# Second attention of a two-layer Macaron network: folded queries, norms from Gram forms, steps of one head

## The chip, the cores and the metric

The kernel runs on one core of a Trainium2 chip. The metric is the device time of one execution in microseconds (us). TensorE multiplies, VectorE, ScalarE and GpSimd (POOL in the rows) work elementwise, and SP issues most of the DMAs. The program writes out every instruction and every semaphore by hand, so each engine works through its own list in order.

## The reference

The input is 8 sequences of 256 tokens with 256 features. It passes six sublayers, each with a layernorm ahead of it and a residual sum behind it: a feed-forward with 4-bit weights (twice), an attention with grouped keys between them, a mixture of 32 experts with two shared ones (twice), and between these the second attention, which the change concerns. Its core:

```python
q = _rmsnorm(x @ wq.T + bq, gq).reshape(B, L, H, D)      # norm over all 16 heads together
k = _rmsnorm(x @ wk.T + bk, gk).reshape(B, L, H, D)
v = (x @ wv.T + bv).reshape(B, L, H, D)
q_all = jnp.stack([q] + [jnp.roll(q, c, axis=-1) for c in CHANNEL_SHIFTS], axis=0)
scores = jnp.einsum('cblhd,bslhd->blhsc', q_all, k_sh) * scale
mixed = jnp.einsum('blhsc,c->blhs', scores, w_mix[0])
attn = jax.nn.softmax(mixed, axis=-1)                    # 16 shifted keys per query
out = jnp.einsum('blhs,bslhd->blhd', attn, v_sh).reshape(B, L, H * D)
return out @ wo.T + bo
```

The rolled queries, mixed by `w_mix`, are one circulant matrix applied to each head's query. The 16 shifts of keys are a mask on the 256 x 256 scores of a sequence.

## The kernel before, in words

Tokens lie along the columns in four chunks of 512 (two sequences each), features on the 128 partitions in two halves. Where a product must be exact, both factors are split into a high part in fp32r and the low rest, and three fp32r products replace one (`product`: high by high, high by low, low by high).

`dequantise_and_normalise` (from line 103) is the first stage. In eight units SP loads codes and broadcasts scales, VectorE cuts bits (`take_bits`) and makes values (`take_values`), ScalarE makes signs and stores, GpSimd multiplies signs by scales (L242). Between them runs the first layernorm over four chunks: means on TensorE (L152), centring on VectorE, squares on ScalarE, variances on TensorE (L162, 16 records of one column a chunk), root, a diagonal (L296), spread (L170), scaling.

`layernorm` (from line 340) does the same for the later sublayers. `feed_forward` (from line 473) takes 16 tiles of weights through gate, up and down. Beside the last three of its four chunks it also splits 48 pieces of the experts' weights into high and low parts (`expert_high`, `expert_low`), one piece a tile, and SP stores them in DRAM for the expert stages. It runs twice: 96 pieces.

`attention` (from line 1279) serves both attentions; `mix` chooses the second. For each chunk of the second one:

- `query_key` projects queries and keys of 16 heads with 12 fp32r products of 512 columns each (L1366 to L1368). ScalarE adds biases and squares both (L1658 to L1661), VectorE sums squares over the heads (L1820, L1821) and casts weights. All queries and keys of the chunk stay in SBUF.
- The sums become inverse norms over tokens: single-column products (L1589), root, reciprocal, diagonal, spread (L1594).
- Then the heads go by in pairs (`step`). The plain fp32 circulant product makes a query (L1501), VectorE scales query and key (L1827, L1830), scores are four plain fp32 products of 256 columns (L1535). VectorE masks, takes the maxima and, behind ScalarE's exponentials (L1711), normalises (L1855, L1859, L1870). TensorE transposes the probabilities (L1549), ScalarE copies them out (L1703), and the context is eight records of plain fp32 (L1564). The context is split (L1720, L1877) and projected out with three-fold products. Values of a pair are projected in two halves of 12 products of 256 columns. GpSimd makes the low parts of the weights (L1439).

The order on TensorE in a step of the second attention is written out by hand:

```python
scores(c, *nxt)
if mix and b == 0:
    values(c, m, 1, proj)
turn_probs(c, m, b)
project_out(c, *prev, ...)
queries(c, m + 1, b)
context(c, m, b)
if mix and b == 1 and last == 0:
    values(c, m + 1, 0, proj)
```

The first attention (`mix` false) already uses three-fold products for scores and context, with the low part of the transposed probabilities made by VectorE (L1839).

## Time and profile before

| What | us |
|---|---|
| median of 3 runs (3043.82 to 3050.99) | 3049.17 |
| the profiled execution | 3036.03 |
| its span, first to last instruction | 3034.2 |
| first attention with its layernorm | about 360 to 934 |
| second attention | 1733.7 to 2542.7 |

Busy shares of the span are 90% for TensorE, 59% for VectorE, 50% for ScalarE and 24% for GpSimd. In the rows, a line gives start, busy time, engine, source line, operation, the tile written and those read, and the number of instructions merged. A bracket holds the idle time ahead of it and what ended that. PE is TensorE and DVE is VectorE. Ends of matmuls are modelled, so two starts tell more of their pace than a busy time does. A plain fp32 matmul stands there as two records.

### The profile page before, as it was taken

The page shows a single profiled execution, that of the slowest core. Times are in us where ns is not written, and L with a number is a line of the kernel's source. Part 1 is how long each engine was busy: PE and PEld are TensorE (multiplying, and loading weights), DVE is VectorE, ACT ScalarE, POOL GpSimd, SP SyncE. Part 2 cuts the span into 40 slices and gives each one's busy share as a digit, 9 for nine tenths or more (in the row PEclk, how much of TensorE's full clock was granted, in tenths as well). Part 3 has the DMA queues.
Part 4 walks back from the last instruction along what each step waited for, and adds up shares of the span by engine and source line. Part 5 has one row for each costly group of instructions (what it writes and reads, how often), then busy time and mean ns, then how long its engine had stood idle before and what let it go on. Part 6 is the DMA issues. An engine that isn't in the chain of part 4 may idle for free. (4 is left out here: it accounts for less than half of the span.)

```text
span 3034.2 us, 47566 instructions
## 1 busy us (share of the span) xinstructions
PE 2734.2 (90%) x13056; PEld 2178.9 (72%) x13056; DVE 1782.3 (59%) x2679; ACT 1506.4 (50%) x3107; POOL 737.0 (24%) x607
## 2 busy tenths in 40 slices
PE   3799978989897999889999789989899898899998
PEld 2688757777775888568777568768677685677776
DVE  7345457777684455555555547657566575645554
ACT  2444357667674444333333366666656664333333
POOL 3500023122223200003343231221312211033433
PEclk6899989999998999889999989999999998999999
DMA  5345411011011355257777421110211110477777
GB/s 169 116 162 187 142 43 37 28 33 35 26 38 45 111 192 192 93 151 241 246 241 242 132 59 33 48 44 29 60 32 38 55 28 18 138 238 239 241 241 227
DMA packets 206755, 354.39 MB, mean 117 GB/s; under 512 B 23080, under 2 KB 52264, under 8 KB 206376
## 3 DMA queue, kind: packets, MB, share of 16 engines
q1 hardware_dynamic: 203144, 345.17, 36.4%
q10 hardware_dynamic: 3552, 8.49, 0.8%
q8 instruction: 30, 0.49, 0.1%
q14 instruction: 29, 0.24, 0.0%
HBM read 294.33 MB, written 59.24 MB: 117 GB/s over the span
## 5 line engine op out<-in xcount | busy, mean ns | idle before, releaser
L765 POOL TENSOR_TENSOR acted_f<-acted_f,w_all_f 128x512 f32<-128x512 f32 x222 | 288.2, 1298 | 603.5 <-ACT acted_f L842 589.3
L1711 ACT ACTIVATE probs_a<-probs_a,minus_peak_a 128x256 f32<-128x256 f32 (+1 forms) x512 | 239.2, 470 | 31.9 <-DVE minus_peak_a L1859 31.9
L1439 POOL TENSOR_TENSOR wi_low_a<-w_in_a,wi_high_a 128x256 fp32r<-128x256 f32 (+1 forms) x98 | 98.7, 1008 | 529.7 <-ACT wi_high_a L1680 529.7
L636 DVE TENSOR_TENSOR prod_f<-acted_f,banks 128x512 f32<-128x512 f32 x128 | 88.0, 687 | 235.7 <-ACT acted_f L603 235.7
L1439 POOL TENSOR_TENSOR wo_low_a<-w_out_a,wo_high_a 128x256 fp32r<-128x256 f32 x128 | 120.7, 943 | 351.5 <-ACT wo_high_a L1685 351.5
L881 DVE TENSOR_TENSOR h_tail_f<-prod_f,h_tail_f 48x512 fp32r<-48x512 f32 x111 | 142.7, 1286 | 85.9 <-ACT h_tail_f L850 85.9
L848 ACT ACTIVATE h_high_f<-prod_f 128x512 fp32r<-128x512 f32 x111 | 70.1, 632 | 241.6 <-DVE prod_f L871 235.5
L1870 DVE TENSOR_TENSOR probs_a<-probs_a,inverse_a 128x512 f32<-128x512 f32 (+1 forms) x256 | 180.8, 747 | 4.4
L786 PE MATMUL banks<-xn_low_f,gu_f 128*128 128x512 f32 (+1 forms) x444 | 174.6, 393 | 0.0
L785 PE MATMUL banks<-xn_high_f,gu_f 128*128 128x512 f32 (+1 forms) x444 | 174.5, 393 | 0.0
L787 PE MATMUL banks<-xn_high_f,gu_f 128*128 128x512 f32 (+1 forms) x444 | 173.4, 390 | 0.0
L873 DVE TENSOR_TENSOR prod_f<-acted_f,banks 48x512 f32<-48x512 f32 x111 | 76.7, 691 | 156.1 <-POOL acted_f L765 155.9
L1855 DVE TENSOR_TENSOR probs_a<-banks,mask_a 128x768 f32<-128x768 f32 (+1 forms) x128 | 139.6, 1091 | 43.4 <-PE banks L1535 32.7
L842 ACT ACTIVATE acted_f<-bank 128x512 f32<-128x512 f32 x111 | 66.4, 598 | 186.8 <-PE bank L787 186.8
L554 PE MATMUL banks<-xn_high_f,gu_high_f 128*128 (+1 forms) x384 | 150.5, 392 | 0.0
L555 PE MATMUL banks<-xn_low_f,gu_high_f 128*128 (+1 forms) x384 | 150.3, 392 | 0.0
L556 PE MATMUL banks<-xn_high_f,gu_low_f 128*128 (+1 forms) x384 | 150.3, 391 | 0.0
L1859 DVE TENSOR_REDUCE minus_peak_a<-probs_a 128x2 f32<-128x512 f32 (+1 forms) x256 | 146.7, 615 | 4.4
L1549 PE MATMUL banks<-ident,probs_a 128*128 128x128 f32 x896 | 121.6, 276 | 18.9 <-DVE probs_a L1870 18.9
L1549 PEld LDWEIGHTS banks<-ident,probs_a 128*128 128x128 f32 x896 | 104.6, 142 | 33.5 <-DVE probs_a L1870 23.5
L1535 PE MATMUL banks<-kT_a,qT_a 128*128 128x256 f32 x512 | 121.3, 380 | 5.6 <-DVE probs_a L1855 5.6
L1564 PEld LDWEIGHTS bank<-pT_a,vs_a 128*128 128x128 f32 x512 | 96.1, 190 | 40.6 <-issue 25.0
(328 smaller groups left out, 8024.3 us busy)
## 6 DMA issues: line engine op xcount, KB each, us to landing
gu_f<-expert_split SPq DMA_DIRECT2D x333, 256.0 KB, 3.0
dn_f<-expert_split SPq DMA_DIRECT2D x222, 256.0 KB, 3.6
expert_split<-ex_split_f SPq DMA_DIRECT2D x96, 512.0 KB, 3.0
w_all_f<-combine_rows SPq DMA_DIRECT2D x111, 256.0 KB, 3.8
ex_raw_f<-in_ffn_raw SPq DMA_DIRECT2D x96, 256.0 KB, 3.4
w_out_a<-in_attn_o SPq DMA_DIRECT2D x128, 128.0 KB, 2.1
w_qk_a<-in_attn_qk SPq DMA_DIRECT2D x64, 256.0 KB, 2.6
gu_sh_f<-expert_split SPq DMA_DIRECT2D x48, 256.0 KB, 2.9
```

The costliest lines, as they stand in the source:

```text
L554: nc.tensor.matmul(out[:], gu_high[:, t, w], k.xn_high[:, kt, cols], start=kt == 0, stop=False)
L555: nc.tensor.matmul(out[:], gu_high[:, t, w], k.xn_low[:, kt, cols], start=False, stop=False)
L556: last = nc.tensor.matmul(out[:], gu_low[:, t, w], k.xn_high[:, kt, cols], start=False, stop=kt == KT - 1)
L765: nc.gpsimd.tensor_tensor(acted[i][z].unsqueeze(1), acted[i][z].unsqueeze(1), w_all[z, bass.ds(n & 1, 1)], ALU.mult).then_inc(weighted[i], 1)
L785: nc.tensor.matmul(out[0:m, :], w, k.xn_high[:, kt, cols], start=kt == 0, stop=False)
L786: nc.tensor.matmul(out[0:m, :], w, k.xn_low[:, kt, cols], start=False, stop=False)
L787: last = nc.tensor.matmul(out[0:m, :], w_low, k.xn_high[:, kt, cols], start=False, stop=kt == KT - 1)
L1439: nc.gpsimd.tensor_tensor(low, raw, high.bitcast(F32), ALU.subtract).then_inc(done, 1)
L1549: last = nc.tensor.transpose(t_ps[:, s, to:to + P], probs[b][:, s, key:key + P], k.ident[:])
L1711: last = nc.scalar.activation(row, row, ACT.Exp, bias=minus_peak[b][:, i, s:s + 1], accum_out=total[b][:, i, s:s + 1])
L1859: last = nc.vector.tensor_reduce(minus_peak[b][:, i], probs[b][:, :, AT[i]:AT[i] + SEEN[i]], AX_X, ALU.max, negate=True)
L1870: last = nc.vector.tensor_tensor(rows, rows, inverse[b][:, i].unsqueeze(2).to_broadcast([P, 2, SEEN[i]]), ALU.mult)
```

## The change

**In the first stage** the weights of the second attention are folded once. For each of 16 heads TensorE computes, in plain fp32, the query weights behind circulant and gains (`M`, so that the folded query of a head is `M` times x and can meet the bare normed key), and two Gram forms, the sums over heads of Wq Wq^T and Wk Wk^T. ScalarE takes the results out of PSUM, splits `M` into high and low with VectorE, and SP stores it. Variance and spread get one PSUM bank each instead of two. The orders become:

```diff
+                def fold_head(h):
+                    g, j, bank = h // PER, h % PER, m_bank[h % 2]
+                    pe.wait_ge(head_in[g % 2], 16 * (g // 2 + 1))
...
+                    for side in range(2):
+                        for kt in range(KT):
+                            w = head_w[:, g % 2, j, side, kt * P:(kt + 1) * P]
+                            nc.tensor.matmul(form_bank[side][:, kt * HID:HID + kt * P], w, head_w[:, g % 2, j, side, kt * P:],
+                                             start=h == 0 and kt == 0, stop=h == HEADS - 1 and kt == KT - 1)
+                            if side == 0:
+                                at = kt * (P + 1)
+                                nc.tensor.matmul(bank[:, at:at + P + 1], w, circ_g[:, h], start=True, stop=True)
...
                 for c in range(NCH):
                     sum_var(c)
+                    fold_head(4 * c)
                     spread_rstd(c)
                     if c + 2 < NCH:
                         sum_mean(c + 2)
+                    for h in range(4 * c + 1, 4 * c + 4):
+                        fold_head(h)
...
                     signs(c + 2)
+                    if c >= 1:
+                        split_high(c - 1)
+                    for h in range(4 * c, 4 * c + 4):
+                        take_head(h)
                 store(NCH)
...
                 take_values(0)
+                make_circ()
+                for h in range(8):
+                    make_circ_g(h)
                 for c in range(NCH):
                     make_diag(c)
...
+                    if c < 2:
+                        for h in range(4 * c + 8, 4 * c + 12):
+                            make_circ_g(h)
+                    if c >= 1:
+                        split_low(c - 1)
```

SP issues, ahead of the first scales, the heads' weights (4 heads, 1 MB, at a time), the shift matrices and the key gains broadcast to all partitions; further heads at units 2, 4 and 6; stores of `M` from unit 5 on, ahead of that unit's scales. ScalarE's last split and six copies of the forms stand between the last stores.

**In the feed-forward stages** key and value weights of the second attention join the experts' pieces: 52 pieces a run. The additional four are split beside tiles 12 to 15 of the first chunk (`SPLIT_FROM`), and SP begins their loads after 15 of the 16 weight tiles.

**The second attention** is a new function, `near_attention`. A first block makes the norms of all four chunks from the forms: |Wx|^2 is x times the form times x.

```diff
+                    for side in range(2):
...
+                            for o in range(KT):
+                                out = k.bank[2 * side + o][:]
+                                for kt in range(o + 1):
...
+                                    nc.tensor.matmul(out, hi, x_high[c % 2][:, kt], start=kt == 0, stop=False)
+                                    nc.tensor.matmul(out, hi, x_low[c % 2][:, kt], start=False, stop=False)
+                                    last = nc.tensor.matmul(out, lo, x_high[c % 2][:, kt], start=False, stop=kt == o)
...
+                    forms(0)
+                    for c in range(NCH):
+                        norms(c)
+                        if c + 1 < NCH:
+                            forms(c + 1)
+                        spread_norms(c)
```

Here VectorE multiplies the forms' output by x, GpSimd adds the two halves, `norms` sums them over the partitions with single-column products, and root, reciprocal and (for keys) diagonal and spread follow. The query's norm is later applied as the exponential's scale and to the maxima.

A second block goes through the heads singly. Keys and folded queries of head h + 2 and half of the values of a pair are projected in step h; scores and context become three-fold fp32r products; normalising goes from VectorE to GpSimd. There is no projection phase ahead of the heads. The orders of one step:

```diff
+                def step(c, m, b):                       # TensorE
+                    h = 4 * m + b
+                    if ahead(m, b, 1):
+                        scores(c, h + 1, (b + 1) % 2)
+                    if ahead(m, b, 2):
+                        keys(c, h + 2)
+                        values(c, h + 2, b % 2)
+                    turn_probs(c, h, b % 2)
+                    if ahead(m, b, 2):
+                        queries(c, h + 2)
+                    if not (isinstance(h, int) and h == 0):
+                        project_out(c, h - 1, first=isinstance(h, int) and h == 1)
+                    context(c, h, b, ahead(m, b, 2))
...
+                def step(c, m, b):                       # ScalarE
...
+                        take_context(c, h - 1)
+                        out_weights_high(c, h - 1)
...
+                        take_keys(c, h + 2, b % 2)
+                        take_values(c, h + 2, (b // 2 + 1) % 2, b % 2)
+                    take_turned(c, h)
+                    if ahead(m, b, 2):
+                        take_queries(c, h + 2, b % 2)
+                    if ahead(m, b, 1):
+                        exponentials(c, h + 1, (b + 1) % 2)
...
+                def step(c, m, b):                       # VectorE
...
+                    invert(c, h, b % 2)
...
+                        context_low(c, h - 1)
...
+                        mask_scores(c, h + 1, (b + 1) % 2)
...
+                        scale_keys(c, h + 2)
...
+                        take_peaks(c, h + 1, (b + 1) % 2)
...
+                        keys_low(c, h + 2, b % 2)
+                        values_low(c, h + 2, (b // 2 + 1) % 2, b % 2)
+                    turned_low(c, h)
...
+                        queries_low(c, h + 2, b % 2)
...
+                def step(c, m, b):                       # GpSimd
+                    h = 4 * m + b
+                    normalise(c, h, b % 2)
+                    if not (isinstance(h, int) and h == 0):
+                        out_weights_low(c, h - 1)
```

Keys and queries share one PSUM bank, values and contexts another. SP loads keys', values' and folded weights already split (they need no work on chip), and raw output weights, which ScalarE and GpSimd split as before. At a chunk's start ScalarE makes the high and GpSimd the low half of the input, behind the last step's work. `macaron` clears one more group of semaphores, with its barrier, ahead of the experts.

## Rows read from the trace of the kernel before

**Rows 1.** Windows by stage: length, busy PE, PEld, DVE, ACT, POOL, clock, DMA, GB/s.

```profile
0.00:25.00 25.00, 9.97 (x26) 5.26 (x27) 13.07 (x24) 5.57 (x5) 7.22 (x6) 0.85 0.78 222
25.00:50.00 25.00, 14.77 (x46) 7.30 (x44) 24.03 (x34) 10.26 (x10) 10.03 (x3) 0.64 0.51 164
...
1733.70:1747.50 13.80, 0.01 (x1) 0.01 (x1) 2.97 (x8) 2.86 (x3) 3.62 (x3) 0.50 0.32 85
1747.50:1796.00 48.50, 48.49 (x192) 36.22 (x192) 23.31 (x43) 36.33 (x60) 19.32 (x15) 0.96 0.30 81
1796.00:1811.30 15.30, 8.02 (x22) 4.96 (x22) 3.88 (x6) 7.49 (x11) 1.26 (x1) 0.67 0.12 35
1811.30:1946.80 135.50, 128.70 (x705) 107.69 (x704) 95.44 (x144) 82.97 (x215) 24.63 (x25) 1.00 0.09 29
1946.80:2542.70 595.90, 549.96 (x2749) 441.98 (x2747) 377.69 (x590) 379.92 (x857) 134.72 (x122) 0.97 0.14 41
```

**Rows 2.** Timeline, VectorE, one pair of heads in the second attention.

```profile
2248.39 1.23 DVE L1855 TENSOR_TENSOR probs_a<-banks,mask_a 128x1024 f32<-128x1024 f32 x1 [1.12 <-PE banks L1535]
2249.65 1.28 DVE L1859 TENSOR_REDUCE minus_peak_a<-probs_a 128x2 f32<-128x512 f32 x2
...
2255.60 0.75 DVE L1877 SCALAR_TENSOR_TENSOR oT_low_a<-bank,vec_a,oT_high_a 128x512 fp32r<-128x512 f32 x1
...
2264.36 1.23 DVE L1855 TENSOR_TENSOR probs_a<-banks,mask_a 128x1024 f32<-128x1024 f32 x1 [1.14 <-PE banks L1535]
```

**Rows 3.** Timeline, TensorE, one head and values.

```profile
2270.40 1.89 PE L1535 MATMUL banks<-kT_a,qT_a 128*128 128x256 f32 x8
2272.13 1.04 PE L1549 MATMUL banks<-ident,probs_a 128*128 128x128 f32 x8
2272.92 0.48 PE L1366 MATMUL bank<-oT_high_a,wo_high_a 128*128 128x512 f32 x1
2273.24 0.40 PE L1367 MATMUL bank<-oT_low_a,wo_high_a 128*128 128x512 f32 x1
2273.47 0.39 PE L1368 MATMUL bank<-oT_high_a,wo_low_a 128*128 128x512 f32 x1
...
2277.09 0.28 PE L1367 MATMUL bank<-wi_low_a,xc_high_a 128*128 128x256 f32 x1
2277.21 0.28 PE L1368 MATMUL bank<-wi_high_a,xc_low_a 128*128 128x256 f32 x1
```

**Rows 4.** Timeline, ScalarE, the same pair.

```profile
2273.20 1.03 ACT L1703 ACTIVATE pT_a<-banks 128x1024 f32<-128x1024 f32 x1 [0.99 <-PE banks L1549]
...
2274.90 0.51 ACT L1711 ACTIVATE probs_a<-probs_a,minus_peak_a 128x256 f32<-128x256 f32 x1 [0.37 <-DVE minus_peak_a L1859]
```

**Rows 5.** GpSimd's costliest group on the page: count, busy us, mean ns, idle before.

```profile
L765 POOL TENSOR_TENSOR acted_f<-acted_f,w_all_f 128x512 f32<-128x512 f32 x222 | 288.2, 1298 | 603.5 <-ACT acted_f L842 589.3
```

**Rows 6.** Timeline, TensorE, first attention: the context of one step.

```profile
479.99 0.39 PE L1366 MATMUL bank<-pT_high_a,vs_a 128*128 128x256 f32 x1 [0.50 <-DVE pT_low_a L1839]
```

**Rows 7.** Timeline, VectorE and GpSimd in the layernorm ahead of the experts.

```profile
1257.62 2.57 DVE L444 TENSOR_TENSOR diag_f<-ident,rstd_f 128x512 f32<-128x512 f32 x1
...
1257.30 2.34 POOL L366 TENSOR_TENSOR xn_low_f<-scaled_f,xn_high_f 128x1024 fp32r<-128x1024 f32 x1 [2.85 <-ACT xn_high_f L429]
```

**Rows 8.** Timeline of the first stage: TensorE, GpSimd, VectorE, the next stage's load.

```profile
14.52 1.84 PE L162 MATMUL bank<-mean_mat,square_dq 128*128 128x1 f32 x16
...
49.93 3.57 PE L162 MATMUL banks<-mean_mat,square_dq 128*128 128x1 f32 x16 [4.48 <-ACT square_dq L204]
...
13.76 3.42 POOL L242 TENSOR_TENSOR dq_signed_scale<-dq_sign,dq_scale 128x1536 f32<-128x1536 f32 x1 [13.32 <-DMA dq_scale<-in_ffn_scales]
...
18.91 3.64 DVE L275 SCALAR_TENSOR_TENSOR dq_done<-dq_bits,dq_signed_scale 128x256 f32<-128x256 f32 x1
...
22.67 0.69 DVE L296 TENSOR_TENSOR diag_dq<-ident,rstd_dq 128x512 f32<-128x512 f32 x1
...
87.92 1.28 ACT L590 ACT_TABLE_LOAD   x1 [10.39 <-PEq L67]
```

More of the change, by code:

```diff
@@ L38 @@
 PIECE, PIECES = 256, 5
-SPLIT_STEPS = 2 * (NCH - 1) * T0
+FORM = HID + P
+SPLIT_FROM = 12
+SPLIT_STEPS = 2 * (NCH * T0 - SPLIT_FROM)
+K_AT, V_AT, M_AT = 170, 186, 2 * SPLIT_STEPS
 PAIRS_AT, FIRST_AT = (SHARED // MI + NE) * NCH, (SHARED // MI + NE) * NCH + NCH
@@ L100, with dequantise_and_normalise @@
 CODE_AT, CODE_SCALE = 22, 2.0 ** 126
-def dequantise_and_normalise(nc, k, packed, scales, w_out, x_t, ident, router):
+def dequantise_and_normalise(nc, k, packed, scales, w_out, x_t, ident, router, a, folded, squares, smalls):
     units, NT = T0 // 2, CH // P
@@ L138, in _ @@
                         load_codes(u + 1)
+                    if u in (2, 4, 6):
+                        load_heads(u // 2)
+                    if u >= 5:
+                        store_folded(u - 5)
                     if u >= 2:
@@ L229, in _ @@
                 store(NCH + 2)
+                split_high(NCH - 1)
+                for side in range(2):
+                    for at, z, factor in ((0, P, 1.0), (P, P, 2.0), (2 * P, P, 1.0)):
+                        last = nc.scalar.activation(form_out[:, side, at:at + z], form_bank[side][:, at:at + z], ACT.Copy,
+                                                    scale=factor)
+                    last.then_inc(forms_taken, 1)
                 store(NCH + 3)
+                act.wait_ge(forms_taken, 2)
+                act.dma_start(squares, form_out[:]).then_inc(forms_stored, 16)
+                act.dma_start(smalls, small_out[:]).then_inc(forms_stored, 16)
+                act.wait_ge(forms_stored, 32)
                 for b in range(2):
@@ L506, in _, with load_weights @@
                 k.prime(sp, ex_stored, by=16)
-                for t in range(T0):
-                    b, before = t % 2, pairs * run + t // 2
+                def load_weights(t):
+                    b = t % 2
                     if t >= 2:
@@ L523, in expert_store, with pass_on @@
                     sp.dma_start(expert_split[per_run * run + s], ex_split[b][:].bitcast(F32)).then_inc(ex_stored[b], 16)
-                expert_load(0)
-                expert_load(1)
-                for s in range(per_run):
+                def pass_on(s):
                     expert_store(s)
@@ L530, in _ @@
                         expert_load(s + 2)
+                ahead = SPLIT_FROM + 3
+                for t in range(ahead):
+                    load_weights(t)
+                expert_load(0)
+                expert_load(1)
+                for t in range(ahead, T0):
+                    load_weights(t)
+                    pass_on(t - ahead)
+                for s in range(T0 - ahead, per_run):
+                    pass_on(s)
                 for b in range(2):
@@ L609, in h_high_part, with expert_high @@
                     nc.scalar.activation(h_high[b][:], prod[b][:], ACT.Copy).then_inc(h_high_done[b], 1)
-                def expert_high(c, t):
-                    b, before = t % 2, (per_run * run + T0 * (c - 1)) // 2 + t // 2
+                def expert_high(c, t, later=0):
+                    b, before = t % 2, T0 // 2 * c + (per_run * run + T0 * later + t - SPLIT_FROM) // 2
                     act.wait_ge(ex_in[b], 16 * (before + 1))
@@ L622, in _ @@
                         split_weights(t + 3)
+                    if t >= SPLIT_FROM:
+                        expert_high(0, t)
                     h_high_part(0, t)
-                with act.Fori(1, NCH) as c:
+                with act.Fori(0, NCH - 1) as c:
                     for t in range(T0):
-                        activate(c, t)
-                        expert_high(c, t)
-                        h_high_part(c, t)
+                        activate(c + 1, t)
+                        expert_high(c, t, later=1)
+                        h_high_part(c + 1, t)
             @block.vector
@@ L642, in h_low_part, with expert_low @@
                                             ).then_inc(h_split[b], 1)
-                def expert_low(c, t):
-                    b, before = t % 2, (per_run * run + T0 * (c - 1)) // 2 + t // 2
+                def expert_low(c, t, later=0):
+                    b, before = t % 2, T0 // 2 * c + (per_run * run + T0 * later + t - SPLIT_FROM) // 2
                     dve.wait_ge(ex_high_done[b], before + 1)
@@ L659, in _ @@
                     product(0, t)
+                    if t >= SPLIT_FROM:
+                        expert_low(0, t)
                     h_low_part(0, t)
-                with dve.Fori(1, NCH) as c:
+                with dve.Fori(0, NCH - 1) as c:
                     for t in range(T0):
-                        product(c, t)
-                        expert_low(c, t)
-                        h_low_part(c, t)
+                        product(c + 1, t)
+                        expert_low(c, t, later=1)
+                        h_low_part(c + 1, t)
                         if t == 0:
-                            add_chunk(c - 1)
+                            add_chunk(c)
                 add_chunk(NCH - 1)
@@ L1995, in ffn0 @@
                 if start:
-                    dequantise_and_normalise(nc, k, a["ffn0_codes"], a["ffn0_scales"], w0, a["x"], a["ident"], a["router"])
+                    dequantise_and_normalise(nc, k, a["ffn0_codes"], a["ffn0_scales"], w0, a["x"], a["ident"], a["router"],
+                                             a, pieces[M_AT:M_AT + HEADS], squares, smalls)
                     k.retire("dq")
@@ L2014, in attn @@
                 layernorm(nc, k, tag, False)
-                attention(nc, k, tag, a, mix)
+                if mix:
+                    near_attention(nc, k, tag, a, pieces, squares, smalls)
+                else:
+                    attention(nc, k, tag, a, mix)
         ffn0("f0", True)
```

560 lines of the change are left out of this document (547 added, 13 removed).

## The prediction

> **What bounds the kernel now.** I read the busy time by stage first, then the timeline of TensorE, VectorE, ScalarE and GpSimd inside the second attention, then the first stage (dequantising). The second attention lasts from 1733.7 to 2542.7 us, 809 us: 13.8 us to start, the first of four chunks in three parts (projections 48.5, norms 15.3, heads 135.5), and three more chunks in 595.9 us, 198.6 each [rows 1]. TensorE is busy in 128.7 of the 135.5 us of heads and in all 48.5 us of projections, at a granted clock of 0.96 to 1.00, so it sets the pace there. In the norms part it is busy for 8.0 of 15.3 us at 0.67: a chain of small waits. One pair of heads comes every 15.97 us (2248.39 to 2264.36) [rows 2]. VectorE, ScalarE and GpSimd have room. The first stage is another matter: there VectorE is busy for 24.03 of 25 us, while TensorE is busy for 14.77 at a clock of 0.64 of full (full is 2.4 GHz, half is 1.2) [rows 1].
>
> **The change part by part: the attention.** Prices on TensorE, start to start at full clock: an fp32r product over 512 columns costs 0.23 us (2273.24 to 2273.47), over 256 columns 0.12 (2277.09 to 2277.21), four plain fp32 products over 256 columns 1.73 together (2270.40 to 2272.13), eight transposes 0.79 [rows 3]. After the change one step handles one head: scores 12 x 0.12 = 1.43 (they were 1.73), context the same 1.43, values 12 x 0.12 = 1.43 (half as much in each step, where a pair of heads had two such halves, so equal), keys 6 x 0.23 = 1.38, folded queries 1.38, output 1.38 plus 0.09 behind the transposes (2272.92 to 2273.24 took 0.32), transposes 0.79. Sum 9.3 us. Before, a head cost 15.97 / 2 = 8.0 us in the steps plus 48.5 / 16 = 3.0 in the projections, 11.0 in all. The folded circulant product and the query half of the norms leave the steps.
>
> Do the other engines fit into 9.3 us? By the rows of like shape VectorE takes the mask over 1024 columns 1.23, two maxima 1.28, five subtractions or scalings over 512 columns up to 0.75 each, the turned low part over 1024 columns 1.23, two small ones at an estimated 0.2 [rows 2]: 7.9 us, less some overlap. ScalarE: turned 1.03, four exponentials at 0.51, and four copies over 512 columns that I estimate at 0.6 from the 1.03 for 1024, so 5.5 [rows 4]. GpSimd: two normalising products over 512 columns at 1.30 [rows 5] and the low output weights over 256 at half that, 3.3. The placing in a step (TensorE's scores start at 0): the reciprocal ends at 0.2, GpSimd normalises until 2.9, TensorE wants the result at 4.2, 1.3 us of slack. The transposes end at 5.0; ScalarE and VectorE split them (0.3 + 1.03 + 1.22 and two handovers of 0.05), ready at 7.7, while folded queries and output cover until 7.85. That margin of 0.15 is the thinnest. The first attention, built in this way, shows such a wait: 0.50 us on its low part in each step [rows 6]. I take 9.4 us for a step, with 9.3 and 10.0 as ends.
>
> A chunk is 13 such steps and a rim. At its start the low half of the input (2.34 us on GpSimd for 1024 columns [rows 7]) waits behind the last context, with ScalarE's work 4.9 us; the first head goes through keys, values, queries, maxima, exponentials and normalising one after the other. From the rows' durations: first keys and values until 2.8, queries 4.2, their copy and low part 5.8, second keys 7.3 (keys and queries share a bank), first scores 8.7, the second keys' scaling and low part 9.6, mask 10.8, maxima 12.3, the second queries' low part 13.1, second scores 14.5, third keys and values 17.3, transposes 18.1 (normalising is just ready), context behind their split 20.8 to 22.2: 22 us for prologue and step 0. The last two steps have no projections to hide behind: transposes at 2.9 and context until 7.8 in the one, maxima, exponentials, normalising, transposes and context until 14.8 in the other, 15 us. Together 42 + 13 x 9.4 = 164 us. SP's loads hide: the wait for the single weight buffers comes about one step ahead of use, and 896 KB a head in 9.4 us is 95 GB/s, below the 222 moved in the first 25 us [rows 1]. The output weights queue behind them and are needed a step later.
>
> The norms become a block of their own ahead of the chunks: constants some 7 us (half of the 13.8 that the stage needed to start [rows 1]), splitting the forms and the first chunk 4 us, then per chunk 18 fp32r products (4.1), VectorE's products 1.4, GpSimd's sum 1.30, and half of 16 single-column products, which take 1.84 at full clock and 3.57 at half [rows 5, 8]. These are serial, since the next forms stand behind the norms in TensorE's order: 8.1 to 10.8 us a chunk, 9.5 taken, 38 for four. With its tail and the start of the next block: 60 us (ends 50 and 70). New length: 60 + 4 x 164 - 4.9 (no first rim) + 4.7 (last output, last addition) = 716 us against 809, a gain of 93. Ends: 110 (steps at 9.3, 50 us of norms) and 50 (steps at 10.0, 70 us).
>
> **The first stage** pays for it. Each of the 16 folds is two forms over 256 and two over 128 columns, two products over 129 and three of one column, all plain fp32: 0.43 x 2, and seven at about 0.23 (two records of 0.115, [rows 8]), 2.5 us at full clock, 4.8 at half. Two bounds follow. If all of it lay beside VectorE's work, only the start would move: heads, circulants and scale rows bring 2.5 MB ahead of the first scales, for which GpSimd already waits 13.32 us [rows 8]; at 222 GB/s that is 11 us, and the first diagonal moves from 22.67 to about 36, with some 4 us of circulants on VectorE behind it (an estimate: 13 short operations of 0.3), of which the 3.6 us that the unit's values lost there are spared: +13. The other end: ScalarE takes the four folds of a chunk ahead of the next chunk's squares. So a chain closes over each chunk: variance, fold, spread 0.9, mean 1.7, three folds, taking the last 0.9, squares 1.1, variance 1.8. SP's stores of finished folds stand ahead of the scale loads of units 5 to 7 and wait for VectorE's split of the chunk before; those units come last, so nothing is late by that. The chain is 16 us at full clock and 28 at half, where VectorE, busy for 24.03 of 25 us [rows 1], was the pace, with some 10 us a chunk (12 with the additions). I take 19, between them, nearer to the full clock because TensorE is now busy for 12 of 16 us. From the variance at 52: two more chunks to 88, the last folds until 100, and behind them 24 us in which the remaining three units, the last split and the stores follow each other and land. That is 124, where the next stage's table load stood at 87.92 [rows 8]: +36 taken, and at half clock throughout +75.
>
> The four additional splitting steps of each feed-forward stage lie beside a full TensorE: nothing, and 0.6 us each without that cover. One more clearing of semaphores with its barrier: 1 us. SP's reordered loads of the split weights come three steps before use: nothing.
>
> One rule bears on the moved normalising. In the layernorm VectorE's diagonal took 2.57 us where another one of its shape takes 0.69, and ended 0.55 after GpSimd's subtraction that had started before it [rows 7, 8]. The Trainium skill ("SBUF — State Buffer", section "Who interferes with whom") states that a VectorE instruction with two SBUF inputs and a GpSimd one that reads SBUF exclude each other wholly, the first to start holding the ports; the row agrees. By that rule the key's low part and the scaled maxima could stop GpSimd, or be stopped. In the placing above GpSimd ends at 3.7 and the key's low part starts at 5.2, so the sum stays; once a step slips, they meet.
>
> **Sum.** -93 + 36 + 1 = -56 us. The profiled execution took 3036.03 us (span 3034.2), which gives 2980; it lies 13 us under the median 3049.17, so the same difference makes 2993 for the median.
>
> **The rivals.** (A) The folds run at half clock because TensorE idles between them: the first stage +75, total -17, 3032. For it speaks the clock of 0.64 there and the single-column products at 3.57 instead of 1.84 [rows 1, 8]; against it, the folds themselves are the work that was missing. (B) The folds hide: +13, total -79, 2970. For it, VectorE had 12 us a unit to do anyway; against it, ScalarE's order. (C) The other side: normalising on GpSimd becomes the pace of each step. Transposes of the next head wait for it, and with them everything. From 0.2 to 4.2 two products have 4.0 us; each microsecond above costs some 60 us over 64 heads. It decides from a pair of 4.9 us. At twice the row (5.2 us, by blocked ports and the broadcast operand, which no GpSimd row shows on its inner dimension) it is +73, total +17: 3066. Against it, the row's 1.30 holds under VectorE's load too. The Trainium skill's rule above would make the pair 4.0 us if each product waited once for a VectorE instruction of 0.7, just at the edge. (D) The context waits a microsecond in every step, as in the first attention but more: 10.4, some +60, total about +4, no change. That the change doesn't do what it says is excluded: the projections' 192 products in 48.5 us [rows 1] have no line left in the code.
>
> **How the numbers follow.** Forecast (-30 to -75) 0.52, A 0.15, B 0.14, C 0.12, D 0.07. A measurement tells 0.2% here, 6 us. Faster: forecast, A and B, 0.81. Same: most of D, 0.05. Slower: C and the rest of D, 0.14. The range goes from B with the attention's better end (-79 and 17 more, 2950) to no change (3050); it leaves out C and part of D.
>
> **What would show it.** In the profile after: steps of the second attention 9.3 to 9.6 us apart, TensorE over 95% busy in them, and context's wait on the low part under 0.3 us; the block of norms 50 to 70 us; the feed-forward's table load at about 124 instead of 87.92; GpSimd's products at 1.30. The forecast is wrong if a step takes 10.4 us or more, or if the first stage ends past 165 us.

## The result, and the profile after

The changed kernel takes 3016.8 us (median of four runs, 3012.8 to 3025.4) against 3048.7 for the kernel before on the same chip; the ratio is 0.9915 [0.9891, 0.9940]. A second comparison with ten runs gave 3024.2 against 3038.7, ratio 0.9944 [0.9927, 0.9961]. So the change is worth 17 to 26 us by the two ratios (their intervals reach from 12 to 33). The forecast was 56.

The profiled execution of after took 3025.43 us (span 3023.6). Each stage is measured here from one of ScalarE's table loads to the next. To see what belongs to one execution, both kernels were profiled a second time:

| stage, us | before | before, again | after | after, again |
|---|---|---|---|---|
| first stage (until the feed-forward's table load) | 87.92 | 90.10 | 146.54 | 145.68 |
| first feed-forward | 272.04 | 272.59 | 272.11 | 270.50 |
| first attention (not touched) | 549.60 | 561.11 | 553.84 | 560.94 |
| second feed-forward, with the additional clearing | 272.39 | 272.23 | 274.53 | 273.82 |
| second attention | 808.83 | 808.79 | 726.18 | 725.76 |

The second attention lost 83 us, the first stage took 56 to 59 back, the additional clearing 1.6 to 2.1. These sum to -22 and -26. The stage that nobody touched moves by 11.5 us between the two profiles of before and by 7.1 between those of after. The first stage moves too: two later profiles with the changed kernel's own first stage (the runs on normalising and on the rims, below) have the table load at 140.58 and 141.38, so the cost there reads as 50 to 59 us.

The windows of after answer to [rows 1] (length, busy PE, PEld, DVE, ACT, POOL, clock, DMA, GB/s): the first stage in slices from 25 to 125 us, then the block of norms and one chunk of heads.

```profile
25.00:50.00 25.00, 19.30 (x91) 15.83 (x91) 18.59 (x49) 3.17 (x11) 7.51 (x3) 0.65 0.31 106
50.00:75.00 25.00, 21.91 (x111) 18.53 (x110) 10.68 (x24) 8.09 (x21) 3.44 (x1) 0.76 0.31 106
75.00:100.00 25.00, 17.01 (x93) 15.38 (x93) 12.52 (x23) 8.01 (x20) 3.44 (x1) 0.77 0.40 137
100.00:125.00 25.00, 12.16 (x74) 10.99 (x74) 9.51 (x14) 6.97 (x16) 6.48 (x2) 0.77 0.61 206
1807.20:1858.70 51.50, 35.71 (x146) 26.70 (x146) 19.35 (x36) 10.00 (x18) 19.55 (x12) 0.77 0.05 15
2030.90:2198.10 167.20, 155.88 (x993) 140.05 (x993) 118.20 (x181) 99.06 (x225) 46.21 (x49) 0.97 0.29 88
```

VectorE, which filled the slice from 25 to 50 us before (24.03 of 25 us), is now busy for 9.5 to 12.5 of 25 us from 50 to 125 us, and TensorE is not full either, with a granted clock of 0.76 to 0.77: nobody is the pace, so waits are. In the heads a chunk takes 167.2 us.

The timeline of VectorE and GpSimd in one step of the second attention after (start, us) is the counterpart of [rows 2, 5]: the reciprocals of two neighbouring heads, and the two normalising products between them.

```profile
1908.95 0.18 DVE L2611 RECIPROCAL inverse_a<-total_a 128x4 f32<-128x4 f32 x1 [1.51 <-ACT probs_a L2523]
...
1909.21 2.04 POOL L2365 TENSOR_TENSOR probs_a<-probs_a,inverse_a 128x512 f32<-128x512 f32 x2 [6.59 <-DVE inverse_a L2611]
...
1918.28 0.18 DVE L2611 RECIPROCAL inverse_a<-total_a 128x4 f32<-128x4 f32 x1 [1.50 <-ACT probs_a L2523]
```

A step is 9.33 us. GpSimd needs 2.04 us for a pair of products, not the 2.6 taken, and then idles for 6.6.

The timeline of the first stage after, on four engines, shows what SyncE (the SP of the sections above, SPq in the rows) does to the folds, and where TensorE's clock falls. Line 149 loads codes, 159 head weights, 153 stores finished folds; 286 takes a fold, 292 splits a group of four, 271 takes a root, 721 loads the feed-forward's table.

```profile
78.69 0.35 SPq L149 DMA_DIRECT2D dq_codes<-in_ffn_codes  x1
79.08 0.43 SPq L153 DMA_DIRECT2D expert_split<-fold_m_split  x1
...
99.94 0.35 SPq L149 DMA_DIRECT2D dq_codes<-in_ffn_codes  x1
100.33 0.43 SPq L159 DMA_DIRECT2D fold_head_w<-in_attn_heads  x1
...
71.29 0.18 ACT L286 ACTIVATE fold_small_out<-banks 128x3 f32<-128x3 f32 x1
85.07 1.06 ACT L292 ACTIVATE fold_m_split<-fold_m_out 128x1024 fp32r<-128x1024 f32 x1 [4.88 <-DMA expert_split<-fold_m_split]
110.26 1.06 ACT L292 ACTIVATE fold_m_split<-fold_m_out 128x1024 fp32r<-128x1024 f32 x1 [8.82 <-DMA expert_split<-fold_m_split]
...
51.71 2.83 PE L200 MATMUL bank<-mean_mat,square_dq 128*128 128x1 f32 x16 [1.54 <-ACT square_dq L267]
54.40 1.20 PE L222 MATMUL banks<-fold_head_w 128*128 128x256 f32 x2
107.61 1.22 PE L222 MATMUL banks<-fold_head_w 128*128 128x256 f32 x2 [10.81 <-DMA fold_head_w<-in_attn_heads]
...
54.57 0.27 ACT L271 ACTIVATE root_dq<-bank,eps 128x4 f32<-128x4 f32 x1 [2.92 <-PE bank L200]
75.59 0.27 ACT L271 ACTIVATE root_dq<-bank,eps 128x4 f32<-128x4 f32 x1 [3.17 <-PE bank L200]
96.84 0.27 ACT L271 ACTIVATE root_dq<-bank,eps 128x4 f32<-128x4 f32 x1 [2.04 <-PE bank L200]
146.54 1.28 ACT L721 ACT_TABLE_LOAD   x1 [11.41 <-PEq L70]
```

The last head weights need only that the folds of heads 4 to 7 are done. ScalarE takes the last of these at 71.29, but the load is issued at 100.33, right behind the codes at 99.94, which wait for VectorE's bits behind the fourth and last root (96.84). Head 12 then waits 10.81 us. The store of the first group goes out at 79.08, also behind codes, though VectorE split that group at 66.77 to 67.99; ScalarE waits 4.88 us for it. The Trainium skill ("DMA: Bandwidth & Descriptors", section "Anatomy of one DMA — SWDGE (gpsimd) path") states that DMA engines do not wait on semaphores: any such wait happens on the issuing sequencer before dispatch. The section follows a transfer of GpSimd; the trace agrees for SyncE's, with 29 us between the load's own condition and its issue.

### The profile page after: what moved, and what is told of

Its sections match the earlier page's. It is cut to its first block and busy times, and to the rows that moved or that the text cites. A ratio compares the mean times of both kernels' runs of the same rounds, so it can differ in the third digit from the quotient of the medians.

```text
span 3023.6 us, 47803 instructions
## 1 busy us (share of the span) xinstructions
PE 2719.0 (90%) x13794; PEld 2233.5 (74%) x13794; DVE 1781.2 (59%) x2690; ACT 1422.3 (47%) x2946; POOL 758.4 (25%) x650
## 5 line engine op out<-in xcount | busy, mean ns | idle before, releaser
L2365 POOL TENSOR_TENSOR probs_a<-probs_a,inverse_a 128x512 f32<-128x512 f32 x128 | 130.7, 1042 | 460.0 <-DVE inverse_a L2611 460.0
L983 ACT ACTIVATE h_high_f<-prod_f 128x512 fp32r<-128x512 f32 x111 | 70.3, 633 | 240.7 <-DVE prod_f L1006 235.0
L1574 POOL TENSOR_TENSOR wi_low_a<-w_in_a,wi_high_a 128x256 fp32r<-128x256 f32 x66 | 56.9, 863 | 395.0 <-ACT wi_high_a L1815 395.0
L2523 ACT ACTIVATE probs_a<-probs_a,scaled_peak_a,q_scale_c_a 128x256 f32<-128x256 f32 x256 | 150.4, 591 | 5.2 <-DVE scaled_peak_a L2607 5.2
L2506 ACT ACTIVATE k_high_a<-kf_a 128x512 fp32r<-128x512 f32 x64 | 40.6, 634 | 179.8 <-DVE kf_a L2581 179.8
L1013 DVE TENSOR_TENSOR h_low_f<-prod_f,h_high_f 128x512 fp32r<-128x512 f32 x111 | 76.8, 692 | 73.5 <-ACT h_high_f L983 73.5
L774 DVE TENSOR_TENSOR h_low_f<-prod_f,h_high_f 128x512 fp32r<-128x512 f32 x128 | 96.3, 753 | 35.4 <-ACT h_high_f L740 34.2
L1846 ACT ACTIVATE probs_a<-probs_a,minus_peak_a 128x128 f32<-128x128 f32 (+1 forms) x256 | 112.9, 446 | 2.3 <-DVE minus_peak_a L1994 2.3
L1501 PE MATMUL bank<-pT_high_a,vs_a 128*128 128x256 f32 (+1 forms) x256 | 74.5, 291 | 37.6 <-DVE pT_low_a L1974 37.6
L920 PE MATMUL bank<-xn_high_f,gu_f 128*128 128x512 f32 x222 | 88.8, 400 | 14.2 <-DMA gu_f<-expert_split 14.2
L740 ACT ACTIVATE h_high_f<-prod_f 128x512 fp32r<-128x512 f32 x128 | 81.0, 633 | 43.0 <-PE bank L701 27.1
```

The costliest lines, as they stand in the source:

```text
L774: nc.vector.tensor_tensor(h_low[b][:], prod[b][:], h_high[b][:].bitcast(F32), ALU.subtract).then_inc(h_split[b], 1)
L920: nc.tensor.matmul(out[0:m, :], w, k.xn_high[:, kt, cols], start=kt == 0, stop=False)
L1846: last = nc.scalar.activation(row, row, ACT.Exp, bias=minus_peak[b][:, i, s:s + 1], accum_out=total[b][:, i, s:s + 1])
L2365: last = nc.gpsimd.tensor_tensor(probs[b][:, :, i], probs[b][:, :, i], inverse[b][:, i].unsqueeze(2).to_broadcast([P, 2, SEQ]), ALU.mult)
L2523: last = nc.scalar.activation(row, row, ACT.Exp, bias=scaled_peak[b][:, i, s:s + 1], scale=q_scale_c[:, i, s:s + 1], accum_out=total[b][:, ...
```

## The experiments

The edits are shown shortened, down to the order that they change.

**The changed kernel again, and the kernel before again.** No edit.

> The changed kernel once more, nothing altered. The two profiles on hand differ outside the two stages that the change rebuilds: first layernorm 22.76 to 25.75 us, first attention 549.6 to 553.84, second layernorm 21.43 to 26.33, first feed-forward after it 272.39 to 274.53. Theory: these 14 us are the one execution that was profiled (it is 9 us above the median of its kernel, that of before 13 below), so they shrink to within 4 us of the kernel before here. Rival: they belong to the changed code (memory placed otherwise, more semaphores), and come again with the same sizes. Ratio to before 0.99.

> The kernel before, unaltered, for a profile beside the others. In the four profiles of changed kernels taken last, the first attention took 560.6 to 561.3 us with the same instructions that took 549.6 in the profile of before and 553.84 in the first profile of after. Theory (the clock of single executions): TensorE's half-clock stretches at the rims of that attention's chunks fall otherwise from execution to execution, and before shows 550 to 562 too. Rival (the change causes it): before shows 549 to 551 again.

The window of the first attention in the second profile of before:

```profile
388.40:949.50 561.10, 487.14 (x2880) 409.96 (x2880) 401.11 (x617) 367.89 (x937) 141.46 (x135) 0.94 0.11 33
```

The same window in the second profile of after:

```profile
440.30:1001.20 560.90, 487.04 (x2880) 409.88 (x2880) 401.24 (x617) 367.92 (x937) 141.58 (x135) 0.94 0.11 33
```

The same 2880 products took 549.6 us at a clock of 0.96 in the first profile of before and 561.1 at 0.94 in the second. The first expectation missed (the 560.9 came again after the change), the second theory held: it belongs to executions, not to the change. A comparison of stages therefore leaves this stage out.

**SyncE's order alone.**

```
 for u in range(units):
+    if u >= 5: store_folded(u - 5)
+    if u == 5: load_heads(3)
     if u + 1 < units: load_codes(u + 1)
-    if u in (2, 4, 6): load_heads(u // 2)
-    if u >= 5: store_folded(u - 5)
+    if u in (2, 4): load_heads(u // 2)
```

> Only SyncE's order in the first stage: the stores of finished folds and the load of the last head group are issued ahead of the codes of units 6 and 7, not behind them. Theory (SP's queue): the fold of head 12 no longer waits for its weights (10.81 us in the changed kernel) and ScalarE's splits no longer for the stores (4.88 and 8.82 us); the feed-forward's table load moves from 146.5 to 131 to 135. Rival (the closed chain of variance, folds, takes and squares sets the pace): the weights come earlier but other waits take their place, and the table load stays within 4 us of 146.5.

Measured: 3003.2 us, ratio to before 0.9878 [0.9848, 0.9908]. The timeline (SyncE, then the end of the stage):

```profile
67.10 0.42 SPq L153 DMA_DIRECT2D expert_split<-fold_m_split  x1
70.00 0.36 SPq L159 DMA_DIRECT2D fold_head_w<-in_attn_heads  x1
77.78 0.34 SPq L149 DMA_DIRECT2D dq_codes<-in_ffn_codes  x1
...
131.62 1.28 ACT L723 ACT_TABLE_LOAD   x1 [11.38 <-PEq L70]
```

Store and load go out at 67.10 and 70.00, no fold waits for weights, and the stage ends 14 to 15 us earlier than in the two profiles of after (9 to 10 against 140.58 and 141.38). The medians, 3003.2 and 3024.2 for the changed kernel on the same chip, are 21 us apart. The theory holds.

**The order of squares and variances alone.**

```
 TensorE, per chunk c:
-    sum_var(c); fold_head(4c); spread_rstd(c); sum_mean(c+2); fold_head(4c+1); fold_head(4c+2); fold_head(4c+3)
+    fold_head(4c); spread_rstd(c); sum_mean(c+2); fold_head(4c+1); sum_var(c+1); fold_head(4c+2); fold_head(4c+3)
 ScalarE, the end of a chunk:
-    take_head(4c) ... take_head(4c+3); take_square(c+1); take_root(c+1)
+    take_head(4c); take_square(c+1); take_head(4c+1); take_root(c+1); take_head(4c+2); take_head(4c+3)
```

> Only the order on TensorE and ScalarE in the first stage: the next chunk's variance stands behind the chunk's second fold instead of its fourth, and ScalarE squares and takes the root between the takes of heads. Theory (the closed chain sets the cycle): the roots come every 14 to 16 us instead of 21.1, TensorE then being the pace (four folds at 2.43, variance 1.84, spread 0.9, mean 1.7), at full clock; the table load falls by 3 x 6 = 18 us to 126 to 130, with the wait for the last head group still there, since the codes in front of it move with the cycle. Rival (half clock is the cause and returns at other places, or VectorE's 11 us a chunk and SP's order hold the cycle): cycles of 19 or more and a gain under 6 us.

Measured: 3003.8 us, ratio 0.9872 [0.9837, 0.9907]; table load at 127.96. In the timeline (ScalarE's roots and a split) one cycle is 14.07 us, where TensorE's queue sets the pace; the next is 18.45, because ScalarE's split stands behind SyncE's store:

```profile
45.92 0.26 ACT L274 ACTIVATE root_dq<-bank,eps 128x4 f32<-128x4 f32 x1 [1.27 <-PE bank L200]
59.99 0.26 ACT L274 ACTIVATE root_dq<-bank,eps 128x4 f32<-128x4 f32 x1 [1.27 <-PE bank L200]
72.48 1.06 ACT L295 ACTIVATE fold_m_split<-fold_m_out 128x1024 fp32r<-128x1024 f32 x1 [4.73 <-DMA expert_split<-fold_m_split]
78.44 0.26 ACT L274 ACTIVATE root_dq<-bank,eps 128x4 f32<-128x4 f32 x1 [3.16 <-PE bank L200]
```

The end is within the forecast; the pace was not 14 to 16 throughout.

**Both orders.**

> The two orders together. If both causes are real and separate, the gains nearly add: the table load at 110 to 118 instead of 146.5, the whole some 30 us below the changed kernel, 2985 us. If they are the same waiting seen twice, it is no better than the better one of the two.

Measured: 2992.2 us, 0.9844 [0.9815, 0.9872]; table load at 119.91, that is 26 to 27 us gained where the parts gave 14 to 15 and 18 to 19. It misses the 110 to 118. TensorE's timeline shows a stretch that is left: the last chunk has no next mean to fill the wait for its squares, and behind 1.22 us of idling the variance takes 2.88 us and the next fold starts 2.74 us later at half clock (the pieces of 128 columns 0.43 us apart; 0.22 at full).

```profile
70.48 2.88 PE L202 MATMUL bank<-mean_mat,square_dq 128*128 128x1 f32 x16 [1.22 <-ACT square_dq L272]
73.22 1.20 PE L224 MATMUL banks<-fold_head_w 128*128 128x256 f32 x2
74.21 0.64 PE L228 MATMUL banks<-fold_circ_g,fold_head_w 128*128 128x129 f32 x2
74.64 0.64 PE L224 MATMUL banks<-fold_head_w 128*128 128x128 f32 x2
```

**Both orders, a later load of the constants, the last variance behind the third fold.**

```
-load_codes(0); load_heads(0); load vec, shifts, w_mix, gk_rows
+load_codes(0); codes 1, scales 0; load_heads(0); load vec, shifts, w_mix, gk_rows
-fold_head(4c+1); sum_var(c+1); fold_head(4c+2)      (chunk 2)
+fold_head(4c+1); fold_head(4c+2); sum_var(c+1)
```

> The two orders together, and two edits of the first stage on top: the folds' constants and first heads are loaded behind the first unit's codes and scales instead of ahead of them, and the variance of the last chunk stands behind that chunk's third fold, so that TensorE does not idle ahead of it (it idled 1.22 us there with both orders, and the next 11 us ran at half clock). Theory (start and clock are separate costs that are left): the first root from 27.8 to about 20, the stretch from 70.5 to 82 at full clock, 5 us less; the table load from 119.9 to 106 to 110. Rival (the folds cannot start before their own loads, and these come later now): the first root moves but the first fold stays near 33, and the table load falls by 5 at most.

Measured: 2980.0 us, 0.9787 [0.9751, 0.9824]; table load at 113.29, 6.6 us earlier than with the orders alone and outside the 106 to 110. The first root comes at 16.42, before the 20 expected, but then VectorE waits for the key gains, and the first fold for VectorE:

```profile
21.53 0.28 DVE L427 TENSOR_SCALAR fold_circ<-fold_shifts,fold_w_mix 128x128 f32<-128x128 f32 x1 [2.40 <-DMA fold_gk_rows<-in_attn_gk_rows]
...
23.96 1.19 PE L228 MATMUL banks<-fold_head_w 128*128 128x256 f32 x2 [7.57 <-DVE fold_circ_g L436]
```

The first fold moved from 33.5 to 23.96, so the rival is wrong on its 33, but the second root came at 39.74 instead of 44.67: of 11.4 us at the first root, 4.9 were left at the second. The edit of the last variance removed the idle time but not the half clock. The last variance starts at 66.62 without a wait, and TensorE has no gap above 0.1 us from 63 to 84 us; still the pieces of 128 columns are 0.43 us apart (72.94 to 73.37, where full speed gives 0.22), and half clock lasts from 69.7 to 79.9 us:

```profile
66.62 1.93 PE L206 MATMUL bank<-mean_mat,square_dq 128*128 128x1 f32 x16
72.94 0.64 PE L232 MATMUL banks<-fold_circ_g,fold_head_w 128*128 128x129 f32 x2
73.37 0.64 PE L228 MATMUL banks<-fold_head_w 128*128 128x128 f32 x2
```

From the fourth root to the table load it took 44.7 us instead of 46.5 with both orders alone: 1.8 of the 5 us expected. Idle time is not all that brings the clock down.

**Useless products ahead of the variances.** Added to the changed kernel:

```
 def sum_var(c):
+    if c >= 1:
+        pe.wait_ge(centred_done, c + 1)
+        for _ in range(6): matmul(mean[c % 2][:, 0:P], mean_mat, mean_mat)
     pe.wait_ge(square_done, c + 1)
```

> Only the first stage of the changed kernel: ahead of each variance from the second on, while ScalarE squares the chunk (TensorE idles 1.54 us there), TensorE does six useless products of 128 columns, 1.3 us, into a tile that is free. In the changed kernel the variance, the fold, the spread and the next mean behind that wait run at half clock: 2.83, 4.70, 1.85 and 2.65 us instead of some 1.84, 2.43, 0.95 and 1.75. Theory (rival A of the prediction, in part: half clock behind the waits is why a cycle takes 21 us and not 19 or less): cycles of 15.5 to 17, the table load at 129 to 134, with the waits for SyncE's queue still there. Rival (the variance's single-column products bring the clock down by themselves): cycles of 20 and more, the table load above 141.

Measured: 3018.9 us, 0.9923 [0.9900, 0.9945]; table load at 146.76, no gain. The timeline (ScalarE, then TensorE):

```profile
53.33 0.26 ACT L275 ACTIVATE root_dq<-bank,eps 128x4 f32<-128x4 f32 x1 [2.04 <-PE bank L204]
69.10 0.26 ACT L275 ACTIVATE root_dq<-bank,eps 128x4 f32<-128x4 f32 x1 [2.04 <-PE bank L204]
78.71 1.06 ACT L296 ACTIVATE fold_m_split<-fold_m_out 128x1024 fp32r<-128x1024 f32 x1 [5.01 <-DMA expert_split<-fold_m_split]
94.70 0.26 ACT L275 ACTIVATE root_dq<-bank,eps 128x4 f32<-128x4 f32 x1 [3.36 <-PE bank L204]
...
80.31 1.19 PE L226 MATMUL banks<-fold_head_w 128*128 128x256 f32 x2 [3.88 <-ACT fold_small_out L290]
105.21 1.22 PE L226 MATMUL banks<-fold_head_w 128*128 128x256 f32 x2 [10.55 <-DMA fold_head_w<-in_attn_heads]
```

The mechanism is there: one cycle takes 15.77 us instead of 21.02. But the next takes 25.60, since split and fold wait for SyncE's store and TensorE, idle, falls back to half clock; the head weights still come 10.55 us late. The gain was turned into a longer wait. Each theory missed in part: the first cycle is the theory's, the table load the rival's.

**SyncE's order and the useless products.** Both edits above.

> SyncE's new order and the useless products ahead of the variances together. With SyncE's order alone the roots came at 53.66, 74.67 and 92.27 us and the table load at 131.62; with the useless products alone the first cycle took 15.77 us instead of 21, but waits for SyncE's stores and head weights took it all back (table load 146.76). Theory (SyncE's queue is the outer limit, the half clock the one behind it): cycles of 15.5 to 17 throughout, the table load at 122 to 127. Rival (the products gain nothing by any order, since the tail of three units behind the folds waits for other things): 130 or above.

Measured: 2999.9 us, 0.9861 [0.9829, 0.9892]; roots at 54.05, 69.82 and 87.20 (cycles of 15.77 and 17.38), table load at 126.55. The end is the theory's, the second cycle is not: behind its variance TensorE runs at half clock again, from 70.3 to 77.1 us, though useless products stood ahead of it and it had no gap above 0.1 us. With SyncE's order alone the same two cycles took 21.01 and 17.60 us.

```profile
70.44 0.64 PE L228 MATMUL banks<-fold_head_w 128*128 128x128 f32 x2
...
126.55 1.28 ACT L727 ACT_TABLE_LOAD   x1 [11.38 <-PEq L70]
```

So the 5 us between 131.62 and 126.55 come from one cycle. The times do not tell the two runs apart (0.9878 and 0.9861 with overlapping intervals), and half clock moves the end by as much between executions. In the profile of the run on the rims, whose first stage is the changed kernel's own, the same cycle takes 17.76 us instead of 21.02 behind the same wait of 1.54 us, as the mean behind the spread is back at full speed (1.88 us instead of 2.80):

```profile
51.23 0.26 ACT L271 ACTIVATE root_dq<-bank,eps 128x4 f32<-128x4 f32 x1 [2.15 <-PE bank L200]
68.99 0.26 ACT L271 ACTIVATE root_dq<-bank,eps 128x4 f32<-128x4 f32 x1 [2.49 <-PE bank L200]
```

There the table load came 4.3 to 5.2 us earlier with SyncE's order as it was. So a shorter half clock can move the end under SyncE's old order too; it did not in the run with useless products alone.

**Normalising back on VectorE** (second attention alone; the pair of products moves from GpSimd's program behind VectorE's reciprocal).

> Only the second attention: the normalising products back on VectorE. There 7.6 us of each 9.33 us step are taken by my count, and two products of about 0.68 make 9.0. Theory (TensorE sets the step, so either engine can do it): steps stay at 9.33 and the rims lose some 0.7 us at three places a chunk, so the stage falls by 4 to 8 us from 726. Rival (GpSimd's help is what keeps VectorE off the path): steps of 9.6 us and more, the stage at 745 or above.

Measured: 3023.3 us, 0.9947 [0.9920, 0.9974]; the second attention takes 731.2 us. Neither number came. In the timeline VectorE's pair takes 1.29 us, and the steps alternate (9.73, 9.45, ...), 9.54 on average over a chunk. The waits between 1890 and 2005 us (us in total, times, longest) name the place:

```profile
PEld bank L2379 <- DVE pT_low_a L2612: 4.4, 11, 0.5
```

Behind a fuller VectorE the turned low part comes late and context's weight load waits 0.4 us in a step. That is rival D at a small scale, and what moving the products to GpSimd spares: 5 us over the stage.

**Useless products at the rims of the second attention.** `keep_busy(n)` is n products of 128 columns into the tile of the turned probabilities while it is free.

```
 project_out, last head:  + keep_busy(7)  ahead of the wait for wo_ready
 prologue:                + keep_busy(3)  ahead of the wait for xc_ready
 step of head 0:          + keep_busy(11) ahead of scores(c, 1)
 steps of heads 14, 15:   + keep_busy(5)  ahead of turn_probs
```

> Only the second attention: TensorE does useless products (128 columns, 0.22 us each, into a tile that is free) in four idle places at the rim of each chunk: 5 ahead of each of the last two transposes, 7 ahead of the last output weights, 3 ahead of the next chunk's first keys, 11 ahead of the second scores. Theory (a chunk took 167.2 us instead of the 164 forecast because first keys, values and second scores of the rim run at half clock after idle time): these run at full clock, chunks come every 163.5 to 164.5 us and the stage takes 712 to 717. Rival (the clock falls all the same, or the products delay the chain): 165 us a chunk or more, the stage at 720 or above.

Measured: 3007.2 us, 0.9875 [0.9833, 0.9917]; the second attention takes 714.3 us instead of 726. TensorE's timeline at the second chunk's start, after first (keys, the first value products), then with the edit (the same):

```profile
2030.87 0.77 PE L2387 MATMUL bank<-xc_high_a,wk_a 128*128 128x512 f32 x1 [0.81 <-POOL xc_low_a L2359]
2033.57 0.41 PE L2387 MATMUL bank<-wv_a,xc_high_a 128*128 128x256 f32 x1
```
```profile
2027.56 0.48 PE L2387 MATMUL bank<-xc_high_a,wk_a 128*128 128x512 f32 x1 [0.57 <-POOL xc_low_a L2359]
2029.03 0.28 PE L2387 MATMUL bank<-wv_a,xc_high_a 128*128 128x256 f32 x1
```

The window of that whole chunk with the edit:

```profile
2025.40:2189.00 163.60, 158.57 (x1055) 143.82 (x1055) 117.93 (x179) 98.86 (x225) 46.20 (x50) 1.00 0.29 90
```

The keys take 2.70 us after and 1.47 with the edit. The chunk is 163.6 us long at clock 1.00, against 167.2 at 0.97: the theory holds.

**All that gained.**

> All edits that gained, together: SyncE's order, the squares and variances first, the later loads of the folds' constants, the last variance behind the third fold, and the useless products at the rims of the second attention. Theory (they act in separate stages): the table load at 111 to 115, the second attention at 712 to 717, together some 44 us under the changed kernel, 0.974 to 0.978 of the kernel before. Rival (what one stage gains the clock takes back in another, as the first attention's 550 to 561 us at equal instructions show it can): 0.980 or more.

Measured: 2972.4 us against 3042.0 for before, 0.9762 [0.9735, 0.9788]. Table load at 111.46, second attention 713.7, all three within the theory. This version beats both kernels.

## Why the prediction was right or wrong

- **Where the kernel was bound** was read rightly. Once queries and keys need only folded weights, the heads are still TensorE's: a step takes 9.33 us (9.4 taken), without a gap on TensorE in the middle of a chunk.
- **Chunks of the attention** came out at 167.2 instead of 164, and the two ends of the four at 6 us more. The rim was summed from durations at full clock. Shown: with TensorE kept busy the chunk takes 163.6. The block of norms was 51.5 us instead of 60. Together -83 instead of -93.
- **The first stage** is the step that failed: +56 to +59 instead of +36 (+50 to +59 with the two later profiles). In the forecast's own terms the last variance came at 94.9 instead of 88, the last fold was taken at 120.1 instead of 100, and the table load stood 26.4 us behind that instead of 24: 7 + 13 + 2. (The sum had lost 2 us of its own: 52 and two cycles of 19 make 90.) Two terms make most of that. The text said of SyncE's stores that "nothing is late by that"; it asked who waits for the scales behind them, not who waits for the stores and for the last head weights, which themselves stand behind codes that wait for VectorE. That is 14 to 15 us, shown by SyncE's order alone. And the cycle was taken as 19 us, nearer to full clock, where it was 21: behind the wait for the squares the variance, the fold, the spread and the mean ran at half clock. That this costs up to 5 us of a cycle is shown (15.77 where the products kept the clock up); its share of the miss is not measured to better than the 6 us by which the stage moves. Why the clock falls behind one variance and not behind another stays open: it fell where no idle time stood ahead. With both edits the last fold is taken at 99.8, as forecast, and the table load comes at 126.55 instead of 124.
- **Rival A** (half clock throughout) had the right mechanism for a part of it, but its 75 is not reached. **Rival B** (hidden, +13): even the best order ends at 111 to 113, +23; the folds are not hidden. **Rival C** is excluded: GpSimd's pair takes 2.04 us where it decides from 4.9. **Rival D**: no wait in the middle of a chunk; it shows up, at 0.4 us, only with VectorE fuller.
- **The rule on the ports** was expected not to bear on the steps, and did not: the key's low part stays at 0.68 us. It does show in the first stage's tail. The timeline after has VectorE's low part, with two SBUF inputs, beside GpSimd's scaling:

```profile
121.94 3.42 POOL L335 TENSOR_TENSOR dq_signed_scale<-dq_sign,dq_scale 128x1536 f32<-128x1536 f32 x1 [16.96 <-ACT dq_sign L261]
...
122.79 3.65 DVE L403 TENSOR_TENSOR xn_low_f<-scaled_dq,xn_high_f 128x1024 fp32r<-128x1024 f32 x1 [3.91 <-ACT xn_high_f L276]
```

It takes 3.65 us where it takes 1.22 in the chunks before, and ends 1.1 us after GpSimd, as one that starts when the other is done. By the Trainium skill ("SBUF — State Buffer", section "Who interferes with whom") the two exclude each other; the trace agrees, at 2.4 us. It is no part of the miss: the kernel before has it at the same place (3.66 us at 68.24).
- **The feed-forwards' additional splitting** cost nothing (272.1 and 270.5 against 272.0 and 272.6). The second feed-forward, which also holds the additional clearing, took 1.6 to 2.1 us more where 1 was forecast; the clearing was not tried alone.

## What to carry to other kernels

Of each transfer that is put into a queue, ask when its own condition is met and what stands ahead of it: a load or a store behind another one's wait is as late as that wait, and whoever needs it becomes part of the chain. Price products that follow a wait at the clock that the rows show behind such waits; where TensorE idles on the path for 1 to 3 us, useless products into a free tile can give it back, as at the rims here, but not always (one cycle of two in the first stage), and another queue's wait can take the gain. Work that fills a stage's idle engine is hidden only if the order on every engine lets the old chain run ahead of it.

## What the runs showed of the hardware

Instructions that nobody changed took 549.6 to 561.1 us in the first attention, at granted clocks of 0.96 and 0.94: the half-clock stretches at the rims of its chunks fall differently from execution to execution, in both kernels (one run with an edit in the first stage alone had 550.1 us there). Where useless products filled the waits, the same rims of the second attention ran at full clock in all three chunks that follow another one. Yet in the first stage the clock fell to half for 10.2 us behind sixteen single-column products (1.93 us) with no idle time ahead of them.
